# Scaling two of a group's four probability tiles on VectorE instead of ScalarE

### What does this kernel compute?

```python
mask = (q_idx >= k_idx) & (q_idx - k_idx < WINDOW)        # WINDOW = 128
scores = jnp.einsum('bhqd,bhkd->bhqk', q, k_rep) * scale
scores = jnp.where(mask[None, None], scores, -jnp.inf)
attn = jax.nn.softmax(scores, axis=-1)                    # exp(s - max) / sum
out = jnp.einsum('bhqk,bhkd->bhqd', attn, v_rep)
```

### Which lines change?

VectorE, right behind the reciprocal, scales the second pair itself and signals it with a semaphore of its own. ScalarE scales the first pair only. TensorE waits for each pair's semaphore ahead of that pair's transposes.

```diff
-FROM_MORE = {"p_final": 2, "nmb": 4}
+FROM_MORE = {"nmb": 4}              # p_final0, p_final1 join FROM_ONE
 ...
                     def shares(g):
                         act.wait_ge(sem("rcb"), t * 4 + g + 1)
-                        for i in range(4):
-                            p, b = divmod(i, 2)
-                            v = prb[:, g % 2, p, b, :]
-                            last = act.activation(v, v, ACT.Copy, scale=rcb[:, g % 2, i:i + 1])
-                            if b == 1:
-                                last.then_inc(sem("p_final"), 1)
+                        for b in range(2):
+                            v = prb[:, g % 2, 0, b, :]
+                            last = act.activation(v, v, ACT.Copy, scale=rcb[:, g % 2, b:b + 1])
+                        last.then_inc(sem("p_final0"), 1)
 ...
                     def sums(g):
                         dve.wait_ge(sem("expb"), 4 * (t * 4 + g + 1))
                         dve.reciprocal(rcb[:, g % 2, :], rsb[:, g % 2, :]).then_inc(sem("rcb"), 1)
+                        dve.wait_ge(sem("rcb"), t * 4 + g + 1)
+                        for b in range(2):
+                            v = prb[:, g % 2, 1, b, :]
+                            last = dve.tensor_scalar(v, v, rcb[:, g % 2, 2 + b:3 + b], None, ALU.mult)
+                        last.then_inc(sem("p_final1"), 1)
 ...
                 for p in range(2):
-                    pe.wait_ge(sem("p_final"), n * 2 + p + FROM_MORE["p_final"] - 1)
+                    pe.wait_ge(sem(f"p_final{p}"), FROM + n)
```

More of the change, by code:

```diff
@@ L42 @@
 FROM = 1
-FROM_ONE = ["y_tp", "pvb", "p_tp", "xn_tp", "qkv_mm", "att_lo", "gelu", "prod", "y_ready", "oT",
+FROM_ONE = ["p_final0", "p_final1", "y_tp", "pvb", "p_tp", "xn_tp", "qkv_mm", "att_lo", "gelu", "prod", "y_ready", "oT",
             "x_updated", "wo_out"]
-FROM_MORE = {"p_final": 2, "nmb": 4}
+FROM_MORE = {"nmb": 4}
 HALF = 64
```

### What did one profiled run look like?

One profiled execution on the slowest core, in us unless ns is written; L12 is line 12 of the kernel. 1 busy time (PEld: TensorE's weight loads), 2 busy tenths in 40 slices (PEclk: granted clock), 3 DMA queues, 4 the chain that ended last, 5 costly groups with the idle time before them and its releaser, 6 DMA issues.

```text
span 1792.5 us, 27245 instructions
## 1 busy us (share of the span) xinstructions
PE 1579.3 (88%) x8266; PEld 1196.4 (67%) x8266; DVE 1105.8 (62%) x2949; ACT 901.1 (50%) x1931; POOL 57.6 (3%) x61
## 2 busy tenths in 40 slices
PE   3339999779997999999598998988998898999998
PEld 3236555555554888788376776767777676887887
DVE  7967666267654444444777877868787776333333
ACT  5422666426665233333276776776776674333332
POOL 3320000100000000000200000000000000000000
PEclk9566999869999999999799999999999999999999
DMA  6440000000000200000100000000000004000000
GB/s 214 155 191 1 1 1 1 2 1 1 1 1 25 117 1 1 0 0 0 27 1 1 1 2 1 0 1 1 1 0 1 1 1 188 1 12 12 0 12 12
DMA packets 19965, 44.35 MB, mean 25 GB/s; under 512 B 7552, under 2 KB 17408, under 8 KB 18304
## 3 DMA queue, kind: packets, MB, share of 16 engines
q1 hardware_dynamic: 19840, 42.96, 6.4%
HBM read 27.23 MB, written 15.73 MB: 24 GB/s over the span
## 4 chain that ended last, share of the span: by engine, by line
PE 71%; DVE 14%; issue 7%; ACT 6%; DVEq 1%; POOL 0%; ACTq 0%; POOLq 0%
PE ps L1209 12%; PE ps L1211 12%; PE ps L1210 12%; PE ps L1456 5%; PE ps L1156 5%; PE ps L1272 5%; PE ps L1288 4%; PE ps L1301 4%; PE ps L1484 4%; ACT prb L675 2%; PE ps L1447 2%; DVE nmax L876 2%; PE ps L1445 2%; PE ps L1446 1%; PE ps L1250 1%
## 5 line engine op out<-in xcount | busy, mean ns | idle before, releaser
L876 DVE TENSOR_REDUCE nmax<-ps 128x1 f32<-128x512 f32 (+3 forms) x304 | 192.7, 660 | 102.5 <-PE ps L1275 69.7
L946 DVE TENSOR_TENSOR prod<-gel,ps 128x512 f32<-128x512 f32 x128 | 88.0, 688 | 217.3 <-PE ps L1211 215.8
L570 ACT ACTIVATE prob<-ps 128x1024 f32<-128x1024 f32 (+1 forms) x192 | 152.1, 812 | 97.9 <-PE ps L1291 69.8
L498 ACT ACTIVATE inh<-prod 128x512 fp32r<-128x512 f32 x128 | 80.9, 632 | 214.9 <-DVE prod L946 214.9
L1272 PE MATMUL ps<-kTa,qTa 128*128 128x512 f32 (+3 forms) x384 | 161.5, 468 | 9.4 <-DVE nmax L876 6.1
L675 ACT ACTIVATE prb<-prb,nmb 128x192 f32<-128x192 f32 x256 | 113.4, 444 | 111.3 <-DVE nmb L1104 111.2
L601 ACT ACTIVATE gel<-ps 128x512 f32<-128x512 f32 x128 | 76.4, 597 | 152.7 <-PE ps L1211 152.6
L949 DVE TENSOR_TENSOR inl<-prod,inh 128x512 fp32r<-128x512 f32 x128 | 89.2, 697 | 89.4 <-ACT inh L498 89.4
L1288 PE MATMUL ps<-qTa,kTa 128*128 128x512 f32 (+3 forms) x384 | 129.2, 411 | 4.6 <-ACT prob L570 4.6
L1456 PE MATMUL ps<-wTb,oT 128*128 128x256 f32 x528 | 119.5, 379 | 0.7 <-ACT oT L498 0.7
L1288 PEld LDWEIGHTS ps<-qTa,kTa 128*128 128x128 f32 x384 | 71.4, 197 | 60.3 <-ACT prob L570 41.3
(11 more groups left out here) (216 smaller groups left out, 3501.8 us busy)
## 6 DMA issues: line engine op xcount, KB each, us to landing
wb_keep<-wTs SPq DMA_DIRECT2D x1, 5120.0 KB, 18.7
wTb<-wb_keep SPq DMA_DIRECT2D x1, 5120.0 KB, 17.7
wqr<-L_attn_b_wq SPq DMA_DIRECT2D x1, 2048.0 KB, 11.6
wor<-L_attn_b_wo SPq DMA_DIRECT2D x1, 2048.0 KB, 14.5
X<-L_attn_a_x SPq DMA_DIRECT2D x1, 2048.0 KB, 10.3
wd_keep<-wdl SPq DMA_DIRECT2D x1, 2048.0 KB, 6.3
wd_keep<-wdh SPq DMA_DIRECT2D x1, 2048.0 KB, 10.8
wlow_keep<-wgl SPq DMA_DIRECT2D x1, 2048.0 KB, 15.2
```

The source lines that it names most:

```text
L570: act.activation(prob[:, step % 2, 2 * v:2 * v + 2, 0:w], ps[:, 3 + 2 * v:5 + 2 * v, 0:w], ACT.Exp)\
L876: dve.tensor_reduce(nmax[:, i, half, h0:h0 + nh], ps[:, 1 + n % 2, 0:nh * w].rearrange("p (h k) -> p h k", h=nh), AX.X, ALU.max, negate=Tr ...
```

### What were the times without the change?

| what | value |
|---|---|
| time, median of 3 runs | 1796.5 us (1790.36 to 1796.54) |
| profiled execution | 1794.32 us, span 1792.5 us |
| busy in the span | PE 1579.3 us, DVE 1105.8 us, ACT 901.1 us |
| windowed attention, 900 to 1494 us: busy | PE 539.24 us, DVE 459.78 us, ACT 409.53 us |
| granted TensorE clock, 900 to 1494 us | 0.97 |

### What happened to the run time?

The kernel now needs 2.1% more time.

| | before | after |
|---|---|---|
| time, median | 1796.5 us (1790.4 to 1796.9, 4 runs) | 1831.2 us (1827.6 to 1838.3, 4 runs) |
| ratio | 1 | 1.0206, 95% interval 1.0168 to 1.0244 |
| span of the profiled execution | 1792.5 us | 1825.8 us |

The kernel became slower by 35 us. The time is lost in the windowed attention alone. In the profile, the stretch from the first group's reciprocal to the last group's is 586.4 us before (904.18 to 1490.53) and 617.9 us after (904.08 to 1522.02), 31.6 of the 33.3 us by which the spans differ.

A forecast was written before the change was run, and what follows sets the result against it. Three engines take turns in the windowed attention, one piece on VectorE; about 0.6 us nearly in full in three groups and 0.4 us in the fourth give 2.2 us a tile, 35 us over 16 tiles: 1830 us, between 1812 and 1845 us.

The forecast's parts named there:

- The main cause: Windowed attention: two scalings put on VectorE between reciprocal and copy, where the turn between engines passes, slow the kernel.
- ScalarE's relief: Two of four scalings leave ScalarE, about 0.74 of 1.48 us a group; counted as nothing, the output copy waits for TensorE.
- About 0.6 us of VectorE per group: Two scalings between reciprocal and copy, each estimated 0.34 us, a little under 0.3 start to start, plus the reciprocal wait.
- In three groups of a tile it shows nearly in full: About 0.6 us a group shows: VectorE runs gapless from copy to next maxima, or TensorE stands waiting for the copy.
- In the fourth about 0.4 us: In a tile's fourth group about 0.4 us shows, since other TensorE work can cover some of the delay.
- The rival that the prediction named: ScalarE's order holds the turn in more groups, its copy comes 0.3 us earlier; about 1785 us; faster by over 0.5%: 0.04.
- The first group's term: First group of each tile: one of three where about 0.6 us of VectorE's added work should show nearly in full.

### Why was the prediction right, and where it missed?

The forecast was 1830 us, and 1831.2 us was measured. The main cause was as forecast: VectorE's added work, about 0.5 us ahead of its copy in every group. One term of the sum was too large, the first group's, and one too small, the fourth group's, in which the fall of TensorE's clock was not counted at all.

**The main cause holds.** VectorE does two more scalings in each of the 64 groups, at a point where the turn between the engines passes through it. Two scalings added there that nothing reads, with ScalarE's work left as it was, gave 1834.6 us and a ratio of 1.0204 to the kernel before, as the change did with 1.0206.

**ScalarE's relief counted for nothing: right.** With its half of the scaling dropped and nothing added to VectorE the kernel took 1798.6 us, ratio 1.0017. What ScalarE saves, it then waits for TensorE: its wait ahead of the output copy grew from 57.9 to 102.4 us in that kernel, and to 130.7 us in the changed one, where the whole stretch is longer too.

**About 0.6 us of VectorE per group: a little too much.** The reciprocal's start to the copy's start went from 0.16 to 0.68 us, and the copy's end moved by 0.51 us. The instruction took 0.318 us where 0.34 us was estimated, and about 0.23 us from start to start where a little under 0.3 us was.

**"In three groups of a tile it shows nearly in full": it was two.** The steps from the second and the third group grew by 0.51 and 0.45 us. The step from the first grew by 0.06 us. There TensorE is still busy with a projection when VectorE's copy ends: in most tiles the value product started 1.34 or 1.37 us behind the reciprocal before and 1.38 us after, while the copy's end went from 0.72 to 1.23 us. One such group, first in the kernel before, then in the kernel after:

```profile
1240.79 0.18 DVE L1111 RECIPROCAL rcb<-rsb 128x4 f32<-128x4 f32 x1 [0.58 <-ACT prb L675]
1240.96 0.56 DVE L1031 COPY PT<-ps 128x384 f32<-128x384 f32 x1
...
1242.16 0.59 PE L1445 MATMUL ps<-PT,vb 128*128 128x256 f32 x2
```

```profile
1258.43 0.18 DVE L1109 RECIPROCAL rcb<-rsb 128x4 f32<-128x4 f32 x1 [0.58 <-ACT prb L675]
...
1259.11 0.55 DVE L1029 COPY PT<-ps 128x384 f32<-128x384 f32 x1
...
1259.81 0.67 PE L1448 MATMUL ps<-PT,vb 128*128 128x256 f32 x2
```

The 0.6 us between the copy and the product took up the delay. The rows shown ahead of the forecast are all of one tile, the first of a pass of the loop; in its first group TensorE did stand idle for VectorE's copy, for 2.71 us. Three tiles of the 16 are so (the product 0.87 us behind the reciprocal), and even in these the step did not grow by more than 0.03 us (in two it shrank, by 0.71 and 0.47 us; why stays open).

**"In the fourth about 0.4 us": the step that failed.** Other TensorE work was to cover some of the delay; it covered next to nothing, and the clock came on top. The step cost 1.01 us on average, 15 us in all. Most tiles lose 0.5 us, as VectorE's late copy now makes TensorE wait again between two transposes. In 5 of 15 tiles the step grew by 2.2 us, because the granted TensorE clock fell behind the gap: the 16 matmuls of the output projection took up to 5.3 us in place of 3.6 us. With the gap filled by 12 idle transposes all of these went back to 3.62 us, and the kernel from 1831.2 to 1819.4 us. So some 10 of the 35 us are the clock (8.5 us by the steps of the trace, about 10 us with the last tile, 11 us by the ratios of the medians), and about 25 us are VectorE's time straight (1819.4 less 1794.1 us, the kernel before measured beside it). The Trainium skill, page "TensorE: Matmul & The Clock Gate", section "What's actually happening", says that the array has two clock states, 1.2 and 2.4 GHz, and that activity is what releases the lower one; the trace agrees, with a granted clock of 0.68 behind the gap and 1.00 with it filled.

**What the place among VectorE's instructions is worth.** With the two scalings put behind the copy the kernel took 1824.0 us, and with the gap filled as well 1809.3 us. The delay of the copy thus counts in the fourth group, while in the second and third moving the scalings gains almost nothing (6.3 and 7.7 us over before in sum with the gap filled, 8.5 and 7.2 us with the scalings ahead of the copy and the gap filled): VectorE has no gap until its next maxima there.

**The rival that the prediction named** was that ScalarE's order holds the turn, so that its relief pays and the time is about 1785 us; that figure came without a working. The relief alone gave 1798.6 us, and its steps differ from those of the kernel before by 0.16 us at most, but for one pair of +0.70 and -0.63 us. So no group shows it.

That the total was met to 1 us is partly luck. The first group's term was 0.6 us too large in effect, 8 to 9 us over the 16 tiles, and the second and third were 0.1 us too large each, some 4 us more. Against these stood the clock's part, 8.5 to 11 us, that was not counted.

### What carries over to other kernels?

Work is worth moving between engines only to where the receiver has a gap. Between three engines that hand work round, list for each step of the round what ends last, in more than one turn of the loop and not only the first, and move nothing onto the one that ends it. A delay of half a microsecond can cost more through TensorE's clock than by itself: here it cost 0.5 us in most tiles, and a further 1.7 us in a third of them. Look at the granted clock of the stretch behind each gap, before and after. Filling a gap with idle transposes is a cheap test of whether the clock is the cause.

### What did the runs show of the hardware that was not expected?

Behind the same idle time the clock falls in one tile and stays in the next. The idle time meant here is that of TensorE in the fourth group, ahead of the 16 matmuls of the output projection, which take 3.6 us at full clock; where there are two gaps, it is their sum. Six kernels left such a count, without the idle transposes:

| kernel | idle time ahead, us | slow tiles of 16 |
|---|---|---|
| before | 1.25 to 1.66 | 0 |
| ScalarE relieved, nothing added to VectorE | 1.33 to 1.75 | 0 |
| after | 1.60 to 2.04 (second gap 0.26) | 6 |
| only the fourth group changed | 1.60 to 2.01 (second gap 0.26) | 6 |
| two VectorE scalings that nothing reads | 1.62 to 2.01 (second gap 0.33) | 8 |
| scalings behind the copy | 1.79 to 2.19 (one gap) | 10 |

In all 47 tiles with at most 1.80 us of idle time the matmuls took 3.6 us. Of the 49 tiles with 1.98 us or more they were slow in 30. In these counts it is the sum that sorts the tiles, and not the longest single gap: none of 16 was slow with one gap of up to 1.75 us, and 8 of 16 were with one of up to 1.68 us and 0.33 us behind it. The amounts between 1.80 and 1.98 us were in no run. The long step costs some 1.7 us whichever kernel it is in. What tells apart two tiles of one kernel with the same idle time was not tried and stays open; each of these counts comes from one profiled execution.
